# Local attention layers: V projected a second time on TensorE instead of being moved by DMA, row maxima in the score and value banks, masks multiplied ahead of the K transposes

## The edit

V_early is no longer copied: eight V fills instead of four come from TensorE for every two pairs, V0 to V3 with the tokens read 32 columns earlier (they go to V_early) and V4 to V7 as before (to V); the DMAs and their semaphore are gone. The maxima leave the rotation of banks 0 to 3 and use banks 6 and 7 (first half) and 4 and 5 (second half), which wait for the quotients and for the logarithm of the previous item. Ahead of each wait for the rotated K, PE multiplies the masks twice into K's own bank, 480 columns each, a result that the transposes overwrite. The order changes too: slot 2 (now K0 and q0) comes before the values product on PE, Y0 and Y1 come one slot earlier, VectorE takes the maxima after one cosine product instead of two, and ScalarE's squares, copies and exponentials are placed anew.

```diff
@@ -1199,12 +1199,12 @@
             a, bb, oo, yy, ff = present(l, b, p)
             names = []
             if yy:
-                names += {1: ['Y0'], 2: ['Y1']}.get(slot, [])
+                names += {0: ['Y0'], 1: ['Y1']}.get(slot, [])
             if a:
-                values_of = {0: {5: [0, 1], 1: [2, 3]}, 7: {}}.get(p, {5: [0], 1: [1]} if p % 2 else {5: [2], 1: [3]})
-                names += [f"V{f}" for f in values_of.get(slot, ())] + {2: ['K0'], 3: ['q0'], 4: ['K1', 'q1']}.get(slot, [])
+                values_of = {0: {0: [0, 1], 5: [2, 3], 1: [4, 5], 3: [6, 7]}, 7: {}}.get(p, {5: [0], 2: [1], 3: [2, 3]} if p % 2 else {0: [4], 5: [5, 6], 1: [7]})
+                names += [f"V{f}" for f in values_of.get(slot, ())] + {2: ['K0', 'q0'], 4: ['K1', 'q1']}.get(slot, [])
             if ff:
-                names += {(3, 3): ['N0'], (3, 4): ['N1'], (5, 2): ['A0'], (5, 3): ['A1', 'A2'], (5, 4): ['A3'], (6, 1): ['A4'], (6, 2): ['A5'], (6, 3): ['Z0'], (6, 4): ['Z1'], (7, 5): ['X0'], (7, 2): ['X1'], (4, 1): ['G0', 'G1', 'G2', 'G3', 'G4', 'G5']}.get((p, slot), [])
+                names += {(5, 3): ['A0', 'A1', 'A2'], (5, 4): ['A3'], (6, 1): ['A4'], (6, 2): ['A5'], (4, 1): ['G0', 'G1', 'G2', 'G3', 'G4', 'G5'], (3, 3): ['N0'], (3, 4): ['N1'], (7, 1): ['X0'], (7, 3): ['X1'], (6, 3): ['Z0'], (6, 4): ['Z1']}.get((p, slot), [])
             return names
 
         def fills_of(l, b, p):
...
@@ -1213,8 +1213,6 @@
             names = []
             names += ["Q0"] if a else []
             names += ["Q1"] if a else []
-            names += ["x0", "x1"] if bb else []
-            names += ["x2", "x3"] if bb else []
             names += ["Q2"] if a else []
             names += ["Q3"] if a else []
             names += late_names(l, b, p, 0)
...
@@ -1360,10 +1358,6 @@
                                 v_weights(l, j + 2)
                             else:
                                 v_weights(following, j - 2)
-                            taken_apart(sp, l, b, p, "V3")
-                            need_apart(sp, pv_full, it - 2)
-                            sp.dma_start(V_early[j % 2][32:128, :, :], V[j % 2][0:96, :, :]).then_inc(v_moved, 16)
-                            sp.dma_start(V_early[j % 2][0:32, 1:UNITS, :], V[j % 2][96:128, 0:UNITS - 1, :]).then_inc(v_moved, 16)
 
                 qk_weights(0, 0)
                 sp.dma_start(base_a[:, :, :], I["c_rot_a"].rearrange("p (t n) -> p t n", t=BT)).then_inc(bases_in, 16)
...
@@ -1395,8 +1389,11 @@
 
                 def maximum(l, b, p, g):
                     r, par = item(l, b, p) - 1, (p + 1) % 2
+                    if isinstance(l, int) and l == 0 and (b, p, g) == (0, 1, 0):
+                        pe.wait_ge(set_low, 8)
                     need(pe, cast_done, r * 4 + (2 * g + 2))
-                    banks = [bank_for(l, b, p, f"x{2 * g + h}") for h in range(2)]
+                    need(pe, (o_done, ln_done)[g], r)
+                    banks = [PS[:, (6, 4)[g] + h, :] for h in range(2)]
                     if not isinstance(l, int):
                         pe.sem_inc(passed, 1)
                     for u in range(2):
...
@@ -1411,7 +1408,7 @@
                                 last = nc.tensor.matmul(banks[h][64 * u:64 * u + 64, KB * i:KB * i + KB], qT_b[par][64 * h:64 * h + 64, at:at + 64],
                                                         kT_b[par][64 * h:64 * h + 64, at:at + KB], start=False, stop=True,
                                                         tile_position=(64 * h, 64 * u), skip_group_check=True)
-                    last.then_inc(full, 2)
+                    last.then_inc(max_full, 1)
 
                 def scores(l, b, p, r):
                     par = (p + 1) % 2
...
@@ -1450,8 +1447,6 @@
                     pair = (p + 7) % 8
                     need(pe, exp_done, r + 1)
                     need(pe, o_done, r)
-                    if p % 2 == 1:
-                        need(pe, v_moved, (r + 2) * 16)
                     if not isinstance(l, int):
                         pe.sem_inc(passed, 1)
                     for m in range(UNITS):
...
@@ -1487,9 +1482,7 @@
                     last.then_inc(full, 1)
 
                 def max_rows(l, b, p):
-                    need(pe, ln_done, item(l, b, p) - 1)
-                    for n in range(4):
-                        taken(pe, l, b, p, f"x{n}")
+                    need(pe, max_found, item(l, b, p) * 4)
                     nc.tensor.matmul(PS[:, 4, 0:128], max_parts[:, :], ident_b[:, :], start=True, stop=True).then_inc(max_turned, 1)
 
                 def outputs(l, b, p, f):
...
@@ -1519,14 +1512,18 @@
                             if f == 0:
                                 need(pe, wv_split, phi * 8 + (8 + 2 * j + 2))
                             bank = bank_for(l, b, p, name)
-                            for c in range(2 * f, 2 * f + 2):
+                            back = QC if f < 4 else 0
+                            for c in range(2 * (f % 4), 2 * (f % 4) + 2):
                                 for n, (m, w) in enumerate(PRODUCTS):
-                                    last = nc.tensor.matmul(bank[:, 256 * (c % 2):256 * (c % 2) + 256], x_parts[b][m][:, PAD + 128 * c:PAD + 128 * c + 128], wv_parts[w][:, :],
+                                    last = nc.tensor.matmul(bank[:, 256 * (c % 2):256 * (c % 2) + 256], x_parts[b][m][:, PAD - back + 128 * c:PAD - back + 128 * c + 128], wv_parts[w][:, :],
                                                             start=n == 0, stop=n == 2)
                             last.then_inc(full, 1)
                         elif kind in "Kq":
+                            bank = bank_for(l, b, p, name)
+                            if kind == "K":
+                                for _ in range(2):
+                                    nc.tensor.matmul(bank[:, 0:480], ident_b[:, :], half_mask[0][:, 0:5, :], start=True, stop=True)
                             need(pe, rot_done, it * 2 + (f + 1))
-                            bank = bank_for(l, b, p, name)
                             lo = 0 if kind == "q" else 128
                             for j in range(4):
                                 last = nc.tensor.transpose(bank[:, 128 * j:128 * j + 128], rot[:, 4 * f + j, lo:lo + 128], ident[:, :])
...
@@ -1591,11 +1588,11 @@
                     if bb:
                         scores(l, b, p, r)
                     late(l, b, p, 1)
+                    late(l, b, p, 2)
                     if bb:
                         if isinstance(l, int) and l == 0 and (b, p) == (0, 1):
                             pe.wait_ge(set_low, 8)
                         values(l, b, p, r)
-                    late(l, b, p, 2)
                     late(l, b, p, 3)
                     late(l, b, p, 4)
 
...
@@ -1676,7 +1673,8 @@
                         if kind == "V":
                             if isinstance(l, int) and l == 0 and (b, p, f) == (0, 0, 0):
                                 act.wait_ge(consts_made, 4)
-                            nc.scalar.copy(V[(p + 1) // 2 % 2][:, 2 * f:2 * f + 2, :].rearrange("p c n -> p (c n)"), bank).then_inc(bank_free, 1)
+                            kept, c = (V_early, V)[f // 4][(p + 1) // 2 % 2], 2 * (f % 4)
+                            nc.scalar.copy(kept[:, c:c + 2, :].rearrange("p c n -> p (c n)"), bank).then_inc(bank_free, 1)
                         elif kind == "K":
                             nc.scalar.copy(kT[p % 2][:, PAD + 512 * f:PAD + 512 * f + 512], bank).then_inc(bank_free, 1)
                         elif kind == "q":
...
@@ -1703,24 +1701,25 @@
                     if a:
                         raw_copy(l, b, p, 0)
                         raw_copy(l, b, p, 1)
+                        raw_copy(l, b, p, 2)
                         square(l, b, p, 0)
-                        raw_copy(l, b, p, 2)
                         raw_copy(l, b, p, 3)
-                    late(l, b, p, 0)
                     if bb:
                         rows_in(r)
+                    late(l, b, p, 0)
+                    late(l, b, p, 5)
                     if a:
                         inverse_norm(l, b, p, 0)
-                        square(l, b, p, 1)
-                    late(l, b, p, 5)
                     if bb:
                         exps(r)
+                    if a:
+                        square(l, b, p, 1)
                     late(l, b, p, 1)
                     if a:
                         inverse_norm(l, b, p, 1)
+                    late(l, b, p, 2)
                     if bb:
                         denominators(r)
-                    late(l, b, p, 2)
                     late(l, b, p, 3)
                     late(l, b, p, 4)
 
...
@@ -1791,7 +1790,7 @@
                                                     ALU.subtract).then_inc(nl_done, 1)
                     if a:
                         if p % 2 == 0:
-                            need(pool, full, fill(l, b, p, "V3") + 1)
```

(26 more changed lines are left out.)

## What the kernel has to compute

```python
qkv = x @ Wqkv                                   # [b, n, 3*1024]
q, k, v = split heads
q = l2norm(q) * qs;  k = l2norm(k) * ksc
q = q * cos * scale + rotate_half(q) * sin * scale
k = k * cos * inv   + rotate_half(k) * sin * inv
bk2, bv2 = look(bk), look(bv)                    # window before + own window: 64 keys
sim = einsum('bhwie,bhwje->bhwij', bq, bk2) * 8
sim = where((it < jb) | (it > jb + 32) | (jb == -1), -max, sim)
out = einsum('bhwij,bhwje->bhwie', softmax(sim), bv2)
x = x + out @ Wo                                 # ... then the feed-forward part
```

## Baseline

| | before |
|---|---|
| median of 3 runs | 5846.18 us (5837.85 to 5848.25) |
| the profiled execution | 5827.37 us, span 5825.6 us |
| mean granted TensorE clock | 0.922 |
| PE / DVE / ACT / POOL busy | 83% / 72% / 61% / 44% |
| DMA V_early<-V | x96 of 768 KB and x96 of 224 KB |
| L1524 matmuls of V in 4400 to 5000 us | 110 of each of the three products |
| L1493 matmuls in 4400 to 5000 us, one an item | 28 |
| 4508.4 to 4863.0 us (354.6 us) | PE 288.51, DVE 260.27, ACT 218.47, POOL 198.68 us busy; granted clock 0.95 |

### Its profile

The page is one execution under the profiler, slowest core; times in us unless marked ns, Lnnn a source line. Parts: engine busy times, 40 slices in busy tenths (PEclk is TensorE's granted clock), DMA queues, the critical chain, the costliest instruction groups (busy, mean ns, idle before and its releaser), DMA issues. The chain is left out here.

```text
span 5825.6 us, 215489 instructions
## 1 busy us (share of the span) xinstructions
PE 4827.3 (83%) x90306; PEld 3628.3 (62%) x90306; DVE 4201.3 (72%) x6116; ACT 3581.2 (61%) x5848; POOL 2549.2 (44%) x2473
## 2 busy tenths in 40 slices
PE   8997996788878788888887899788888888888887
PEld 3334442677767677776776433677777677777776
DVE  7876655777777677777775787777777777777775
ACT  5784654565656566666655578565666656666655
POOL 1101100555555555555554110565555555555553
PEclk8997997899999999999998899899999999999999
DMA  0000000211111111111111000111111111111111
GB/s 13 2 2 6 2 3 8 56 38 44 42 37 45 41 39 42 40 46 37 38 49 27 4 2 2 55 39 44 41 38 48 39 38 42 43 42 38 43 45 32
DMA packets 145026, 187.80 MB, mean 32 GB/s; under 512 B 36501, under 2 KB 125873, under 8 KB 134809
## 3 DMA queue, kind: packets, MB, share of 16 engines
q1 hardware_dynamic: 144024, 173.57, 11.2%
HBM read 68.26 MB, written 1.05 MB: 12 GB/s over the span
## 5 line engine op out<-in xcount | busy, mean ns | idle before, releaser
L1754 POOL TENSOR_TENSOR cross<-raw,tab_b 128x512 f32<-128x512 f32 x768 | 1150.9, 1523 | 248.6 <-ACT raw L1628 245.5
L740 DVE TENSOR_REDUCE arena<-PS 128x1 f32<-128x512 f32 (+3 forms) x1408 | 828.4, 646 | 218.8 <-PE PS L553 132.6
L691 ACT ACTIVATE arena<-PS 128x1024 f32<-128x1024 f32 (+1 forms) x704 | 668.7, 968 | 201.5 <-PE PS L576 126.1
L1760 POOL CAST kT_b<-kT 128x512 bf16<-128x512 f32 x384 | 236.8, 617 | 1248.5 <-ACT kT L1681 1248.5
L1865 DVE TENSOR_TENSOR rot<-rot,inv_norm 128x1024 f32<-128x1024 f32 x384 | 653.2, 1701 | 164.1 <-ACT inv_norm L1644 151.7
L1628 ACT COPY raw<-PS 128x512 f32<-128x512 f32 x768 | 444.6, 594 | 467.6 <-PE PS L1485 434.1
L1842 DVE TENSOR_TENSOR rot<-PS,tab_a 128x512 f32<-128x512 f32 x768 | 504.5, 685 | 269.6 <-ACT raw L1628 186.9
L1432 PE MATMUL PS<-qT,kT 64*64 64x32 f32 x24576 | 439.2, 223 | 193.8 <-issue 193.5
L1858 DVE TENSOR_TENSOR rot<-rot,cross 128x1024 f32<-128x1024 f32 x384 | 537.2, 1399 | 44.2 <-POOL cross L1754 31.1
L1485 PE MATMUL PS<-w_qk_high,x_high 128*128 128x256 f32 x1536 | 490.9, 320 | 86.9 <-ACT kT L1681 30.6
L1432 PEld LDWEIGHTS PS<-qT,kT 64*64 64x64 f32 x24576 | 411.9, 139 | 204.6 <-issue 204.2
(11 more groups left out here) (259 smaller groups left out, 11946.1 us busy)
## 6 DMA issues: line engine op xcount, KB each, us to landing
V_early<-V SPq DMA_DIRECT2D x96, 768.0 KB, 5.7
w_qk<-in_w_pairs SPq DMA_DIRECT2D x196, 128.0 KB, 2.1
V_early<-V SPq DMA_DIRECT2D x96, 224.0 KB, 5.9
w_v<-in_w_pairs SPq DMA_DIRECT2D x100, 128.0 KB, 2.2
w_o<-in_w_out_pairs SPq DMA_DIRECT2D x192, 64.0 KB, 1.8
xs<-staged SPq DMA_DIRECT2D x24, 224.0 KB, 2.5
w<-in_L_ffn_W SPq DMA_DIRECT2D x12, 341.0 KB
q_parts<-max_rows SPq DMA_DIRECT2D x192, 2.0 KB
```

What stands on the lines that cost most here:

```text
L691: nc.scalar.activation(PT[u % 6].rearrange("p (a n) -> p a n", a=2)[:, :, first_q:512], PS[:, 2 * (u % 2):2 * (u % 2) + 2, first_q:512], A ...
L740: nc.vector.tensor_reduce(maxima[:, 2 * m + h, qt, kh:kh + 1], bank[:, 0:keys_of(qt, kh)], AX.X, ALU.max).then_inc(bank_free, 1)
L1754: nc.gpsimd.tensor_tensor(dst[:, :, :, o:o + 32], src[:, :, :, other:other + 32], tab[:, :, o:o + 32].unsqueeze(2).broadcast_to([128, 8, 2 ...
```

## A guess before measuring

PE was taken to bound the local layers. Second projection +284, masks +88, bank wait -200 and moves -225 gave -53 us; clock and order perhaps 25 more gained: 5770 us, range 5620 to 5910.

## Timing with the edit

The edit saved 1.7% of the run time.

The kernel after takes 5745.19 us (median of 4 runs, 5735.43 to 5751.45) against 5844.28 us before on the same chip: a ratio of 0.983, 95% interval 0.9813 to 0.9847, so 99 us or 1.7% faster. The forecast was 5770 us.

What follows compares the result with a forecast made beforehand.

Steps and rivals of the forecast that it cites:

- The masks: Two mask products ahead of each of two K transposes: 177 us in all, half counted as hidden, so +88 us.
- PE sets the pace: In the local layers PE bounds the kernel: busy 83% of the span, about 17.4 of an item's 21.4 us.
- The wait of the maxima for a bank: Second half of the maxima waits for VectorE's cosine product to free a bank: 228 us nearly all goes, 200 counted.
- The order: K0 transposed ahead of the values, covering the exponential, gives perhaps 25 us together with a steadier clock.
- The second projection of V: Twelve more V products an item, all on PE, over 192 items: +284 us.
- The moves of V_early: PE's instructions arrive late behind these DMAs, stalling scores and values; three quarters of the stalls go: -225 us.
- the forecast's own rival: Stalls are PE's own instruction supply and stay; with masks fully paid, about 6080 us, half of that 5960; slower: chance 0.27.
- the sum of -78 us: The four terms' -53 us, with perhaps 25 us more gained from a steadier clock and K0 transposed earlier.

## Looking back

### Why the time fell, and where the prediction was right and wrong

The main cause: the row maxima left the PSUM banks that they shared with the projections, and the engines' streams were put in another order, with VectorE reducing the maxima ahead of its second cosine product. Neither pays alone. With the banks alone the kernel took 5895 us against 5840 for the kernel before in the same rounds (ratio 1.008). With the order alone, which has to leave VectorE's maxima where they were, it took 5868 against 5847 (1.004). With both it took 5700 against 5840 (0.975, 141 us less). The masks and the exchange of the moves of V_early for a second projection of V give part of that back: the masks added make it 5725 us, the exchange on top 5745 us.

- **"PE sets the pace" held.** PE was busy 83% of the span before and 89% after. Not all of the gain is idle time, though: banks and order together took 68 us off PE's idle time and 44 us off the busy time of the same 90306 products, at a mean granted clock of 0.926 against 0.922.
- **The wait of the maxima for a bank, forecast at 200 us gained because banks 4 to 7 are free by then.** The wait did go, 224.5 us in the span, and the new banks cost only 15.7 us of waiting for the quotients. Undoing the banks and the early maxima in the finished kernel cost 257 us. But the step took a freed wait for freed time. PE only reaches the next thing that needs VectorE sooner: with the banks alone it waited 154.6 us for the maxima themselves, which VectorE took behind two cosine products, and the stalls at the scores grew by 94 us. Taking the maxima behind one cosine product brought the first to 48.7 us and the kernel from 5895 to 5782 us.
- **The order, put at 25 us together with a steadier clock, was the term most mis-sized.** Given the banks it is worth 195 us (5895 to 5700), 113 of them by the one swap on VectorE, which can't be made without the banks. The other 83 us come only with the banks too; without them the same pieces lost 20. So banks and order are one term, not two, and only because the forecast counted the banks as if the order were there did the sum come out near.
- **The second projection of V, forecast at +284 us.** With the masks and the moves present in both kernels it cost 129 us, the moves starting later in the one with it. Its products do take PE time, 258 us more busy, but PE stood idle 122 us less: the wait for the rotated K went from 76.1 to 40.8 us and that for the maxima from 40.9 to 16.5 us.
- **The moves of V_early, forecast at -225 us as stalls of PE behind them.** Run on top of the second projection they cost 109 us. The mechanism was right and the size half. Gaps of PE inside a run of scores or values end 1.1 to 1.6 us after a 16.4 KB packet of the instruction queue has landed, 99% of 126 before and 96% of 78 after, so they are PE's instruction supply; the 38 that meet a move before last 3.21 us on average, the others 1.53 us, as the packet then starts 0.8 us after the gap began and not 1.2 us ahead of it. The forecast took three quarters of the stalls for the moves', but a move only lengthens a stall, and those without any stay: 107 us in the kernel after. So the forecast's own rival, that the stalls are PE's instruction supply and stay without the move, holds for about half of the term. Projection and moves nearly cancel: 5704 us with V projected twice and 5700 with V by DMA, both without masks, where the forecast had 59 us lost.
- **The masks, forecast at +88 us, half hidden.** They cost 41 us: taken out alone, the kernel went from 5745 to 5704 us. Their products take 157 us, and PE stood idle 94 us less with them. Nor do they hold the clock: 0.98 and 0.97 in the two stretches without them, 0.98 in both with them. By the Trainium skill (TensorE: Matmul & The Clock Gate, Part 1) the gate knows two rates and activity lifts the throttle; the trace agrees in so far as the clock was higher where PE stood idle less: without masks it was 0.95 and 0.94 with V by DMA and 931 us idle, 0.98 and 0.97 with V projected twice and 737 us idle. With V by DMA the clock was higher with the masks, 0.96 in both, and they still cost 25 us (5700 to 5725).

So the sum of -78 us stood near the measured -99 us because errors cancelled, which is luck. The projection and the moves were each about twice too large, with opposite signs, and together 39 us too dear; the masks were 47 us too dear; and the banks and the order together brought 141 us where 225 were counted.

### What to carry to other kernels

A wait that is removed is worth what the engine finds behind it: before counting it, follow the engine to its next wait on the same neighbour and see where that neighbour does the work it will ask for. Buffers and order then have to be changed and tried together, as either alone can lose (1.008 and 1.004 here, 0.975 together), and some orders are only open once the buffers allow them. Work added to a busy engine costs less than its own duration where gaps take part of it in, and a product that only fills a wait is worth trying with and without once the gaps are closed.

### What was not expected of the hardware

A DMA of 1 MB between two SBUF places, for which PE stood waiting 9.7 us in all in the kernel before and not at all in the kernel that has it on top of the second projection, cost that one 109 us, over 96 executions, 1.1 us each, as stalls of PE with no releaser and as longer busy time at a lower clock. PE never stood waiting for the DMA's data there; the packets that bring its instructions started later beside it. How often the two meet depends on where in the item the moves start: of the gaps inside scores and values, 38 met over 0.6 MB of data traffic in the kernel before, 55 with the banks alone (287 us of stalls at the scores) and 9 with the order alone (114 us), all three with the same 173.57 MB on the data queue. Without any moves a gap still lasts 1.26 us on average.
